# Gate bias on VectorE, finer reads of the dispatch table, four projections in a row and a plainer tail

## What was changed

The gate's bias is added by VectorE when it takes the logits out of PSUM, and not by matmuls; the first pair's logits wait for each half of the tokens by itself. The table write is issued by ScalarE behind its own copy, and not by SyncE. The first pair's rows for steps 3 to 7 are read step by step, and the rows of steps 0 to 2 after the first two parts of the second pair; both halves of a part count on one semaphore. `g_buf` has eight buffers and not six. From step 8 on TensorE expands four steps and then projects four. The last step is projected like the others; its accumulator is copied by ScalarE in two halves, turned back by TensorE, and VectorE adds the residual, which a matmul did before. GpSimd's order of multiplications and additions moves with this.

```diff
@@ -23,14 +23,14 @@
 NEWTON = 3
 PLAIN = 3
 TRIPLE = 3
-G_BUFS = 6
+G_BUFS = 8
 S_BUFS = 4
 XD_BUFS = 4
 EPS_C, EPS_T = 1e-6, 1e-5
 
 ROW_PARTS = (slice(0, 2), slice(2, 4))
 TOKEN_PARTS = ((slice(0, 3), slice(3, 4)), (slice(0, J),))
-DISPATCH_PARTS = ((slice(3, 4), slice(4, 5), slice(5, EP), slice(0, PLAIN)), (slice(0, 1), slice(1, 2), slice(2, 4), slice(4, EP)))
+DISPATCH_PARTS = (tuple(slice(k, k + 1) for k in range(PLAIN, EP)) + (slice(0, PLAIN),), (slice(0, 1), slice(1, 2), slice(2, 4), slice(4, EP)))
 
 
 PLACES = {
@@ -188,10 +188,10 @@
             sem("share_made"), sem("first_found"), sem("first_weighed"), sem("dispatch_made"))
         dispatch_T, dT_kept = sem("dispatch_T"), sem("dT_kept")
         dispatch_out = sems("dispatch_out", PAIRS)
-        disp_in = [[sems(f"disp_in{q}_{i}_", 2) for i in range(len(DISPATCH_PARTS[q]))] for q in range(PAIRS)]
+        disp_in = [sems(f"disp_in{q}_", len(DISPATCH_PARTS[q])) for q in range(PAIRS)]
         h1_made, h2_made, silu_done, hidden_made, xd_made = sem("h1_made"), sem("h2_made"), sem("silu_done"), sem("hidden_made"), sem("xd_made")
         y_made, y_kept, weighed, summed = sem("y_made"), sem("y_kept"), sem("weighed"), sem("summed")
-        projected, acc_kept, acc_T, last_left, last_right = sem("projected"), sem("acc_kept"), sem("acc_T"), sem("last_left"), sem("last_right")
+        projected, acc_kept, acc_left, acc_right, acc_T, last_left, last_right = sem("projected"), sem("acc_kept"), sem("acc_left"), sem("acc_right"), sem("acc_T"), sem("last_left"), sem("last_right")
         o_half, o_made, o_left, o_right = sem("o_half"), sem("o_made"), sem("o_left"), sem("o_right")
         o_out = sems("o_out", PAIRS + 1)
 
@@ -264,22 +264,18 @@
             sp.dma_start(gb[:, :], gate_b.partition_broadcast(P)).then_inc(gb_in, 16)
             sp.dma_start(w3[:, :, :], ffn_w3.rearrange("e h o -> h e o")).then_inc(w3_in, 16)
 
-            def write_table(q):
-                sp.wait_ge(dT_kept, q + 1)
-                sp.dma_start(dispatch[q].rearrange("e j p -> (e j) p"), dT[:, q, :]).then_inc(dispatch_out[q], 16)
-
             def read_table(q, parts):
 
                 sp.wait_ge(dispatch_out[q], 16)
                 for i in parts:
                     own = DISPATCH_PARTS[q][i]
                     for two in range(2):
-                        sp.dma_start(disp[halves[two], q, own, :], dispatch_v[two, q, own, :].partition_broadcast(HALF)).then_inc(disp_in[q][i][two], 16)
-
-            write_table(0)
-            read_table(0, (0, 1, 2, 3))
-            write_table(1)
-            read_table(1, (0, 1, 2, 3))
+                        sp.dma_start(disp[halves[two], q, own, :], dispatch_v[two, q, own, :].partition_broadcast(HALF)).then_inc(disp_in[q][i], 16)
+
+            read_table(0, range(EP - PLAIN))
+            read_table(1, (0, 1))
+            read_table(0, (EP - PLAIN,))
+            read_table(1, (2, 3))
             sp.wait_ge(o_made, 1)
             sp.dma_start(out_v[:, 0, :], o_buf[:, 0, :]).then_inc(o_out[0], 16)
             sp.wait_ge(o_left, 1)
@@ -330,8 +326,8 @@
             def arrive(q, k):
                 for own, arrived in zip(DISPATCH_PARTS[q], disp_in[q]):
                     if k == own.start:
-                        for two in range(2):
-                            pool.wait_ge(arrived[two], 16)
+
+                        pool.wait_ge(arrived, 2 * 16)
 
             def scale(n):
                 q, k = divmod(n, EP)
@@ -363,21 +359,22 @@
             weights(1)
             for n in range(4, EP):
                 scale(n)
+            scale(8)
+            scale(9)
             weigh(0)
             weigh(1)
+            scale(10)
             add(1)
-            scale(8)
-            scale(9)
             weigh(2)
+            scale(11)
             add(2)
-            scale(10)
-            scale(11)
             scale(12)
+            scale(13)
 
             pool.wait_ge(acc_kept, 1)
             pool.wait_ge(summed, PLAIN - 1)
             nc.gpsimd.tensor_tensor(acc[:, 0, :], acc[:, 0, :], y_buf[:, 0, :], ALU.add).then_inc(summed, 1)
-            for n in range(13, STEPS):
+            for n in range(14, STEPS):
                 scale(n)
 
         @block.scalar
@@ -433,6 +430,8 @@
             def keep_dispatch(q):
                 act.wait_ge(dispatch_T, q + 1)
                 nc.scalar.activation(dT[:, q, :], dispatch_psum, ACT.Copy).then_inc(dT_kept, 1)
+                act.wait_ge(dT_kept, q + 1)
+                act.dma_start(dispatch[q].rearrange("e j p -> (e j) p"), dT[:, q, :]).then_inc(dispatch_out[q], 16)
 
             def keep_plain(n):
                 act.wait_ge(y_made, n + 1)
@@ -466,13 +465,12 @@
             silu(5)
             for n in range(6, STEPS):
                 silu(n)
-                if n == 9:
+                if n == 11:
                     act.wait_ge(projected, scaled(EP - 1))
                     nc.scalar.activation(acc[:, 0, :], acc_psum[0][:, :], ACT.Copy).then_inc(acc_kept, 1)
-            act.wait_ge(projected, scaled(STEPS - 2))
-            nc.scalar.activation(acc[:, 1, :], acc_psum[1][:, :], ACT.Copy).then_inc(acc_kept, 1)
-            act.wait_ge(last_left, 1)
-            nc.scalar.activation(o_buf[:, 1, 0:J * C // 2], ps_last[0][:, 0:J * C // 2], ACT.Copy).then_inc(o_left, 1)
+            act.wait_ge(projected, scaled(STEPS - 1))
+            for own, kept in zip(columns, (acc_left, acc_right)):
+                nc.scalar.activation(acc[:, 1, own], acc_psum[1][:, own], ACT.Copy).then_inc(kept, 1)
 
         @block.vector
         def _(dve):
@@ -612,11 +610,15 @@
 
             def search(c):
                 dve.wait_ge(logits_made, c + 1)
+
+                dve.wait_ge(gb_in, 16)
                 if c == 0:
                     for i in range(2):
-                        last = nc.vector.tensor_copy(lg[:, c, i::2, :], bank[6 + i][:, 0:J // 2 * E].rearrange("p (j e) -> p j e", e=E))
+                        last = nc.vector.tensor_tensor(lg[:, c, i::2, :], bank[6 + i][:, 0:J // 2 * E].rearrange("p (j e) -> p j e", e=E),
+                                                       gb[:].unsqueeze(1).broadcast_to([P, J // 2, E]), ALU.add)
                 else:
-                    last = nc.vector.tensor_copy(lg[:, c], bank[7][:, 0:J * E].rearrange("p (j e) -> p j e", e=E))
+                    last = nc.vector.tensor_tensor(lg[:, c], bank[7][:, 0:J * E].rearrange("p (j e) -> p j e", e=E),
+                                                   gb[:].unsqueeze(1).broadcast_to([P, J, E]), ALU.add)
                 last.then_inc(logits_kept, 1)
                 dve.wait_ge(logits_kept, c + 1)
                 for j in range(J):
@@ -677,11 +679,13 @@
             for n in range(3, STEPS):
                 for e in range(2):
                     hidden(n, e)
-                if n == 13:
+                if n == 14:
                     finish_first(0)
                     finish_first(1)
-            dve.wait_ge(last_right, 1)
-            nc.vector.tensor_copy(o_buf[:, 1, J * C // 2:], ps_last[1][:, 0:J * C // 2]).then_inc(o_right, 1)
+            for i, (turned, done) in enumerate(((last_left, o_left), (last_right, o_right))):
+                own = slice(i * J // 2 * C, (i + 1) * J // 2 * C)
+                dve.wait_ge(turned, 1)
+                nc.vector.tensor_tensor(o_buf[:, 1, own], ps_last[i][:, 0:J // 2 * C], xs[:, 1, own], ALU.add).then_inc(done, 1)
 
         @block.tensor
         def _(pe):
@@ -780,28 +784,18 @@
             def logits(c):
                 for h in range(2):
                     pe.wait_ge(gw_in[h], 16)
-                pe.wait_ge(gb_in, 16)
                 if c == 0:
 
                     pe.wait_ge(conv1_kept, PAIRS)
                     pe.wait_ge(pooled_kept, PAIRS)
-                    pe.wait_ge(xst_left, 1)
-                    pe.wait_ge(xst_right, 1)
                 else:
                     pe.wait_ge(dT_kept, 1)
                     pe.wait_ge(xst_kept, 1)
-                if c == 0:
-                    for h, part in enumerate(halves):
-                        first_row = slice(part.start, part.start + 1)
-                        nc.tensor.matmul(bank[6 + h][:, 0:J // 2 * E], ones[first_row, :], gb[first_row, :].unsqueeze(1).broadcast_to([1, J // 2, E]),
-                                         start=True, stop=False)
-                    for j in range(J):
-                        part = halves[j % 2]
-                        last = nc.tensor.matmul(logits_psum(c, j), xst[part, c, j * P:(j + 1) * P], gw[part, :], start=False, stop=(j >= J // 2))
-                else:
-                    nc.tensor.matmul(bank[7][:, 0:J * E], ones[0:1, :], gb[0:1, :].unsqueeze(1).broadcast_to([1, J, E]), start=True, stop=False)
-                    for j in range(J):
-                        last = nc.tensor.matmul(logits_psum(c, j), xst[0:HALF, c, j * P:(j + 1) * P], gw[0:HALF, :], start=False, stop=(j == J - 1))
+                for j in range(J):
```

(55 more changed lines are left out.)

## The computation

```python
x = x + conv(layernorm_over_channels(x))     # per image: covariance of the 64 channels, five Newton steps to its
                                             # square root, mean of its columns, two small convolutions, sigmoid gate
t = tokens(x)                                # 32 x 256 tokens of 64 channels
t = t + ffn(layernorm_over_channels(t))

def ffn(x, gate_w, gate_b, w1, w2, w3):      # 16 experts, hidden size 128
    logits = jnp.einsum('bsd,de->bse', x, gate_w) + gate_b
    probs = softmax(logits)
    top_probs, top_idx = top_k(probs, 2)
    top_probs = top_probs / sum(top_probs)
    dispatch = sum(one_hot(top_idx, 16) * top_probs[..., None], axis=-2)
    h1 = jnp.einsum('bsd,edh->bseh', x, w1)
    h2 = jnp.einsum('bsd,edh->bseh', x, w2)
    hidden = silu(h1) * h2
    expert_out = jnp.einsum('bseh,eho->bseo', hidden, w3)
    return jnp.einsum('bseo,bse->bso', expert_out, dispatch)
```

## Baseline

| | |
|---|---|
| measured time, median of 3 | 85.13 us (84.74 to 85.36) |
| the profiled execution's own time | 85.95 us |
| its span on the slowest core | 84.1 us (cores 81.5 to 84.1) |
| TensorE matmul busy | 71.8 us, 85% of the span |
| VectorE busy | 44.9 us, 53% |
| ScalarE busy | 31.9 us, 38% |
| GpSimd busy | 32.9 us, 39% |
| chain that ended last | TensorE 63%, DMA 15%, VectorE 9% |
| DMA `disp<-dispatch` in that chain | 11% of the span |

### Its profile

The page is one execution under the profiler, slowest core; times in us unless marked ns, Lnnn a source line. Parts: engine busy times, 40 slices in busy tenths (PEclk is TensorE's granted clock), DMA queues, the critical chain, the costliest instruction groups (busy, mean ns, idle before and its releaser), DMA issues.

```text
span 84.1 us, 1330 instructions; the slowest of 8 cores (81.5 to 84.1 us)
## 1 busy us (share of the span) xinstructions
PE 71.8 (85%) x400; PEld 36.2 (43%) x400; DVE 44.9 (53%) x175; ACT 31.9 (38%) x80; POOL 32.9 (39%) x58
## 2 busy tenths in 40 slices
PE   0039999976679999999697899999999999999980
PEld 0015766965448333363251334435244243452770
DVE  5598635426882978359516332735708438458010
ACT  6005523432120335653637024706636255055210
POOL 6156000220600260023635999999659930000000
PEclk9999999999999999999999999999999999999997
DMA  0312994810000000295997049699800000010002
GB/s 9 124 23 67 205 195 85 191 33 8 0 0 0 0 0 16 56 179 118 254 228 173 16 131 151 100 246 211 166 0 0 8 0 0 0 62 0 0 0 62
DMA packets 8295, 6.56 MB, mean 78 GB/s; under 512 B 3424, under 2 KB 6240, under 8 KB 8288
## 3 DMA queue, kind: packets, MB, share of 16 engines
q1 hardware_dynamic: 8288, 6.47, 36.5%
HBM read 6.14 MB, written 0.33 MB: 77 GB/s over the span
## 4 chain that ended last, share of the span: by engine, by line
PE 63%; DMA 15%; DVE 9%; SPq 3%; POOL 3%; issue 2%; ACT 1%; DVEq 0%; POOLq 0%
PE bank L818 14%; PE bank L853 13%; PE bank L826 12%; DMA disp<-dispatch 11%; PE bank L690 7%; SPq L277 3%; DMA xs<-in_x 3%; PE bank L823 2%; DMA dispatch<-dT 2%; PE bank L872 2%; PE bank L717 2%; PE bank L705 2%; POOL xd L345 2%; DVE stats L492 1%; DVE tn L519 1%
## 5 line engine op out<-in xcount | busy, mean ns | idle before, releaser
L651 DVE TENSOR_TENSOR g_buf<-s_buf,bank 128x512 f32<-128x512 f32 x32 | 22.0, 688 | 20.9 <-ACT s_buf L447 19.5
L818 PE MATMUL bank<-xst,w_in 64*128 64x512 f32 x64 | 32.6, 643 | 0.0
L447 ACT ACTIVATE s_buf<-bank 128x512 f32<-128x512 f32 x32 | 19.1, 597 | 22.9 <-PE bank L818 22.7
L826 PE MATMUL bank<-xd,w_in 64*128 64x512 f32 x52 | 23.5, 605 | 0.8 <-POOL xd L345 0.8
L345 POOL TENSOR_TENSOR xd<-xst,disp 128x512 f32<-128x512 f32 x13 | 16.3, 1271 | 10.7 <-DMA disp<-dispatch 9.1
L818 PEld LDWEIGHTS bank<-xst,w_in 64*128 64x128 f32 x64 | 11.9, 199 | 11.4 <-issue 11.1
L853 PE MATMUL bank<-g_buf,w 128*64 128x512 f32 x48 | 11.6, 605 | 0.0
L826 PEld LDWEIGHTS bank<-xd,w_in 64*128 64x128 f32 x52 | 8.7, 186 | 5.1 <-issue 2.8
L823 PE MATMUL bank<-xst,w_in 64*128 64x512 f32 x12 | 8.2, 816 | 0.0
L705 PE MATMUL bank<-ident,xn 128*128 128x128 f32 x4 | 1.8, 461 | 5.6 <-DVE xn L552 5.6
L853 PEld LDWEIGHTS bank<-g_buf,w 128*64 128x64 f32 x48 | 2.9, 136 | 8.0 <-DVE g_buf L651 4.5
(11 more groups left out here) (122 smaller groups left out, 87.7 us busy)
## 6 DMA issues: line engine op xcount, KB each, us to landing
disp<-dispatch SPq DMA_DIRECT2D x4, 384.0 KB, 9.4
w_in<-in_L_ffn_w SPq DMA_DIRECT2D x4, 256.0 KB, 6.8
disp<-dispatch SPq DMA_DIRECT2D x8, 128.0 KB, 3.3
disp<-dispatch SPq DMA_DIRECT2D x2, 512.0 KB, 8.9
w<-in_L_ffn_w SPq DMA_DIRECT2D x1, 512.0 KB, 6.8
disp<-dispatch SPq DMA_DIRECT2D x2, 256.0 KB, 6.3
xs<-in_x SPq DMA_DIRECT2D x2, 128.0 KB, 2.1
out<-o_buf SPq DMA_DIRECT2D x1, 128.0 KB, 1.7
```

Of the source, the lines that this page charges most:

```text
L447: nc.scalar.activation(s_buf[:, done % S_BUFS, :], ps_h1[done % TRIPLE][:, :], ACT.Silu).then_inc(silu_done, 1)
L651: nc.vector.tensor_tensor(g_buf[:, n % G_BUFS, e, :], s_buf[:, done % S_BUFS, :], ps_h2[done % TRIPLE][:, :], ALU.mult).then_inc(hidden_ma ...
L818: nc.tensor.matmul(ps_h1[done % TRIPLE][:, :], w_in[halves[1 - e], k, e, :], xst[halves[1 - e], q, :], start=True, stop=True).then_inc(h1_ ...
L826: nc.tensor.matmul(ps_h2[done % TRIPLE][:, :], w_in[own, k, e, :], xd[own, (scaled(n) - 1) % XD_BUFS, :], start=True, stop=True).then_inc( ...
```

## Measured

Change in run time: +2.1%.

The changed kernel took 86.95 us (median of 4, 86.27 to 88.08), the kernel before 84.94 us on the same chip: a ratio of 1.0209, with a 95% interval of 1.0122 to 1.0295. It is slower, by 1.2 to 3.0%, where 81.3 us were forecast. The profiled execution, 88.08 us, was a slow run, which the ratio leaves out; the other three took 86.27, 86.88 and 87.03 us.

What follows compares the result with a forecast made beforehand. The prediction took TensorE, close to continuously busy from first expansion to last matmul, as the bound. It summed 0.7 + 0.3 + 2.0 + 0.5 + 1.0 - 0.7 = 3.8 us, from 85.13 to 81.3 us, range 79.6 to 83.2.

Steps and rivals of the forecast that it cites:

- Bias on VectorE: First pair's logits: bias matmuls go and half the token matmuls run earlier; about 1.0 us at most, counted as 0.7 us.
- The 0.3 us counted for the second pair: Second pair's logits: removing the bias matmuls there was said to be worth 0.3 us.
- The table: Dispatch table reads: read a step at a time, late parts put back, step 5's part is there when TensorE wants it; 2.0 us.
- Fewer changes between projections and expansions: TensorE's order: two changes go, each with a first matmul of 0.62 us against 0.43 for its neighbours; 0.5 us.
- The tail: Kernel's end: one plain projection, two half copies on ScalarE with turns, and a last add replacing a copy; 1.0 us less.
- What was counted against the change: Costs set against the savings: ScalarE's table writes, 0.2 us, and GpSimd perhaps late for step 11, 0.5 us; 0.7 us.
- GpSimd coming late for step 11: Second pair: first pair's last part lands behind two parts of the second, so GpSimd may be late; 0.5 us lost.
- ScalarE's issue of the table writes: ScalarE's queue: issuing two table writes was said to cost 0.2 us.
- That rival: GpSimd, stuck behind the late part, starves the four expansions by 3 us or more; ends at 86.2 us; slower: chance 0.03.

## Review

### Why the prediction was wrong

**The main cause.** The row of four expansions in the second pair lets TensorE ask for GpSimd's products for steps 10 and 11 without the pause of two projections (1.87 us) that lay ahead of them, while the table's reads and GpSimd's own order deliver them later than before. With the row alone turned back into rows of two, the changed kernel fell from 86.95 to 83.50 us, 3.45 us less (3.1 us by the two ratios to the kernel before, 1.0209 and 0.9842). With the row kept, but the read of 768 KB and five GpSimd operations for the plain steps left out, it took 81.81 us, and the time from the projection of step 5 to the next block fell from 10.9 to 13.3 us to 8.1 us on all cores. The row costs nothing by itself, and 3.45 us with this supply.

**The sum of the parts.** Bias and tail alone: 84.9 to 82.9 us, so -2.0. The reads, ScalarE's write and GpSimd's order on top, in rows of two: 83.5 us, so +0.6, which the intervals (0.974 to 0.986 and 0.979 to 0.989 of the kernel before) don't tell from nothing. The traces show both signs in it: up to the first projections of steps 3 and 4 the new reads saved 0 to 0.5 us, and the pair of steps 10 and 11 took up to 1.0 us longer. The row of four on top of that: +3.45, to 86.95 us.

**Bias on VectorE, counted 0.7 us for the first pair.** Right in kind, too small: from VectorE's copy of the right half to the first expansion it went from 1.60 to 0.53 us, 1.07 us less. The 0.3 us counted for the second pair wasn't measured by itself.

**The table, counted 2.0 us.** Reading it a step at a time was to remove TensorE's wait for step 5's part. This step failed. It was read off one core, the slowest, on which step 5's part landed late: from the projection of the last plain step to the first projections of steps 3 and 4 (48.44 us) it took 6.56 us, on the other seven 4.6 to 5.1 us. In the changed kernel it took 4.6 us on every core, so the wait went, but only one core had it in that size.

```profile
48.44 1.94 PE L853 MATMUL bank<-g_buf,w 128*64 128x512 f32 x8
```

The transfer's lateness differed from core to core, and a single core's wait isn't the kernel's. And what was gained ahead was taken from behind: with the old reads GpSimd weighed the plain steps at 46.2 to 55 us (in the kernel with bias and tail alone), around the products for steps 8 and 9, while the second pair's reads were under way. GpSimd there, slowest core (L350 and L356 are the weighing and its additions, L345 the products):

```profile
46.20 2.50 POOL L350 TENSOR_TENSOR y_buf<-y_buf,disp 128x512 f32<-128x512 f32 x2
...
50.01 2.52 POOL L345 TENSOR_TENSOR xd<-xst,disp 128x512 f32<-128x512 f32 x2
...
53.82 1.27 POOL L356 TENSOR_TENSOR y_buf<-y_buf 128x512 f32<-128x512 f32 x1
55.14 2.51 POOL L345 TENSOR_TENSOR xd<-xst,disp 128x512 f32<-128x512 f32 x2
```

With the new ones it stood idle in just those microseconds, 2.23, 1.63 and 3.34 us on the slowest core, and had the weighing still to do when steps 10 and 11 were due.

**Fewer changes between projections and expansions, counted 0.5 us.** Two changes at 0.62 against 0.43 us make 0.4 us and not 0.5. The size was about right, but only where the products are in time. In the kernel without the weighing, core 0 went from the projection of step 5 to its last matmul in 26.27 us; in that with bias and tail alone, in rows of two, in 26.97 us: 0.7 us.

**The tail, counted 1.0 us.** The last step as a plain projection, with the residual added by VectorE, gave 0.83 us from the last block of projections to the end.

**What was counted against the change, 0.7 us.** Here lay the error that turned the sign. GpSimd coming late for step 11 was counted at 0.5 us and ScalarE's issue of the table writes at 0.2. The prediction named the right mechanism, that GpSimd would be stuck behind the late part and starve the row of four, but priced it too low in the sum, where the row of four cost 3.45 us, and gave the full form, 3 us or more and a time of 86.2 us, next to no chance (0.03 for any slower kernel). That rival was nearly what happened. Its 86.2 us is loosely added up: without the table's 2.0 us and with 3 us in place of 0.5 the sum gives 85.8. It had not laid GpSimd's sequence beside TensorE's demands. Between the product of step 10 and that of step 11 stand an addition and a weighing, so three operations of 1.27 us, 3.7 us with their gaps, end with step 11's product, while TensorE takes 1.7 us for a step. The trace has the wait that follows from it, 1.6 us at step 11 on every core. With GpSimd's products for steps 10 and 11 put ahead of the weighing the kernel took 85.32 us, with the late part read early 86.10 us, with both 85.39 us, none near 81.3: the wait shrinks and moves, between steps 9, 10, 11 and 12. On the slowest cores GpSimd could begin the product for step 10 at 56.3 us with the one order of reads and at 56.6 us with the other, since the part has the same bytes ahead of it; with 768 KB fewer it was at 52.8 us. The 0.2 us counted for ScalarE's two writes weren't measured by themselves; each takes its queue 0.45 to 0.48 us to issue.

**The clock.** On the slowest core of the profiled execution the granted clock fell to a mean of 0.87 and 0.70 in the 8 us behind the waits, and 16 projection matmuls took 5.28 us and not 3.65. That is 1.6 us more on this core, which sets the time; the other seven kept the full clock there. It comes on top of the wait: the core with the next longest stretch, 12.7 us, kept its clock. In two more of the four executions, of 87.03 and 86.88 us, the slowest core had a mean clock of 0.98 too. In the fourth no core was below 0.99, and it still took 86.27 us, 1.3 us more than the kernel before. So the loss of clock isn't needed for the change to be slower; its share in the 86.95 us is open, since no run took it away by itself.

### What to carry to other kernels

Before an order of work is made denser on the engine that bounds the kernel, write the times at which it will ask for each input beside the times at which the supplying engine, in its own program order, and the transfers can have it; here four expansions in a row saved 0.7 us of switching and yet cost 3.45 us net by asking 1.9 us sooner. Work of a helper engine that is only needed later is best done in its idle time, so its data shouldn't be read last merely because its result is used last. A wait seen on the slowest core is to be looked up on the others before it is put into the sum.

### What the runs showed of the hardware

A wait cost more than the view of waits names. In the changed kernel the stretch of four expansions on the slowest core was 5.23 us longer than in the kernel without the weighing (13.31 against 8.08 us), with 3.77 us of waits named. With GpSimd's products put ahead of the weighing, a named wait of 0.53 us at step 12 went with a block that was 1.9 us longer on every core (13.1 against 11.2 us). The rows show where the rest goes. The two kinds of product, L812 from the tokens and L820 from GpSimd's `xd`, stand on different halves of the partitions for each expert and usually run in pairs, a new matmul on each half every 0.43 us. The Trainium skill, in "TensorE: Matmul & The Clock Gate", Part 3, says that matmuls on different row groups run at once; the trace agrees, with starts 0.01 us apart in such pairs. Around a wait the pairs come apart:

```profile
54.86 1.44 PE L812 MATMUL bank<-xst,w_in 64*128 64x512 f32 x3
...
63.08 1.04 PE L812 MATMUL bank<-xst,w_in 64*128 64x512 f32 x2
```

Ahead of the wait of step 10 the last two of the three matmuls run without a partner, and at the end of the row of four another two do, while the other half of the partitions has nothing to do. All of it counts as busy. Two such pieces of 0.86 us are 1.7 us, near the 1.46 us that no wait names; that they make up all of it is an estimate.

The time that a small write took to land went with the bytes read ahead of it, and no gain of another queue is visible. The second pair's table write, 32 KB, landed 3.9 to 6.0 us after its issue on the eight cores of the kernel before, where SyncE issued it behind 2 MB of reads. In the changed kernel ScalarE issued it behind 1.25 MB, and it landed after 1.8 to 2.7 us. With ScalarE still issuing it, but the 768 KB for steps 0 to 2 read ahead of it, it took 4.6 to 6.3 us, and 5.1 to 7.2 us with GpSimd's products moved as well. The Trainium skill, in "DMA: Bandwidth & Descriptors", section "Issuing engines are not separate DMA queues", holds that issuing from several engines only saves the time of the issue itself; these traces agree.
